# One f32 product with up to 128 stationary columns in place of four with 32 each

### Which function is being tuned?

```python
x = x + jnp.tanh(g_xattn[0]) * _L0_xattn_ref(_layernorm(x), ctx_768, ...)   # one head of 128
x = x + jnp.tanh(g_ffn[0]) * _L0_ffn_ref(_layernorm(x), ...)                # blockwise FP4, gate/up 352 wide, silu
x = x + jnp.tanh(g_xattn[1]) * _L1_xattn_ref(_layernorm(x), ctx_768, ...)   # 16 heads of 8, then W1, relu, W2
x = x + jnp.tanh(g_ffn[1]) * _L1_ffn_ref(_layernorm(x), ...)                # 8 experts, the best one for each token

query = jnp.einsum('bqi,ih->bqh', image_features, Wq) + bq                   # in _L0_xattn_ref
key = jnp.einsum('bkt,th->bkh', text_features, Wk) + bk
value = jnp.einsum('bkt,th->bkh', text_features, Wv) + bv
scores = jnp.einsum('bqh,bkh->bqk', query, key) * scale
attended = jnp.einsum('bqk,bkh->bqh', jax.nn.softmax(scores, axis=-1), value)
```

### What was edited?

The helper `mm4` goes, and its calls in the code (18 steps of each batch) call `mm` with the same operands. Nothing else is touched: same order, same waits, same tiles, same arithmetic type.

```diff
-        def mm4(o, l, r, start=True, stop=True):
-
-            for j in range(4):
-                last = nc.tensor.matmul(o[32 * j:32 * j + 32, :], l[:, 32 * j:32 * j + 32], r, start=start, stop=stop,
-                                        skip_group_check=True)
-            return last
-
...
-                mm4(psD[:, :], wk0[:, :], ctxT[:, :]).then_inc(*ape.step(b, "k0"))
+                mm(psD[:, :], wk0[:, :], ctxT[:, :]).then_inc(*ape.step(b, "k0"))
...
-                        last = mm4(psX[:, c * D:(c + 1) * D], ctxT[:, c * P:(c + 1) * P], w[:, :])
+                        last = mm(psX[:, c * D:(c + 1) * D], ctxT[:, c * P:(c + 1) * P], w[:, :])
...
-                    mm4(psD[:, :], q0T[:, t * P:(t + 1) * P], k0T[:, :]).then_inc(*ape.step(b, f"s{t}"))
+                    mm(psD[:, :], q0T[:, t * P:(t + 1) * P], k0T[:, :]).then_inc(*ape.step(b, f"s{t}"))
...
-                        last = mm4(psD[:, 0:D], p0T[:, c * P:(c + 1) * P], v0[:, c * D:(c + 1) * D], c == 0, c == NC - 1)
+                        last = mm(psD[:, 0:D], p0T[:, c * P:(c + 1) * P], v0[:, c * D:(c + 1) * D], c == 0, c == NC - 1)
...
-                    mm4(psG[:, 0:FI], xqT[:, t * P:(t + 1) * P], guT[:, 0:FI]).then_inc(*bpe.step(b, f"gate{t}"))
+                    mm(psG[:, 0:FI], xqT[:, t * P:(t + 1) * P], guT[:, 0:FI]).then_inc(*bpe.step(b, f"gate{t}"))
...
-                    last = mm4(psX[:, c * LQ:(c + 1) * LQ], ff_w1[:, c * D:(c + 1) * D], oT[:, :])
+                    last = mm(psX[:, c * LQ:(c + 1) * LQ], ff_w1[:, c * D:(c + 1) * D], oT[:, :])
```

More of the change, by code:

```diff
@@ L651, in _ @@
                 pe.wait_ge(*kv_act.after(b, "v0"))
-                mm4(psX[:, :], wk1[:, :], ctxT[:, :]).then_inc(*kv_pe.step(b, "k1"))
+                mm(psX[:, :], wk1[:, :], ctxT[:, :]).then_inc(*kv_pe.step(b, "k1"))
             for name, w in (("v0", wv0), ("v1", wv1)):
@@ L679, in _ @@
                 pe.wait_ge(*aact.after(b, "aT"))
-                mm4(psD[:, 0:LQ], wq0[:, :], lnT[:, :]).then_inc(*ape.step(b, "q0"))
+                mm(psD[:, 0:LQ], wq0[:, :], lnT[:, :]).then_inc(*ape.step(b, "q0"))
             for t in range(NT):
@@ L734, in _ @@
                     pe.wait_ge(*bdve.after(b, f"u{t}"))
-                    mm4(psG[:, 0:FI], xqT[:, t * P:(t + 1) * P], guT[:, FI:2 * FI]).then_inc(*bpe.step(b, f"up{t}"))
+                    mm(psG[:, 0:FI], xqT[:, t * P:(t + 1) * P], guT[:, FI:2 * FI]).then_inc(*bpe.step(b, f"up{t}"))
                 @step(f"hqT{t}")
@@ L751, in _ @@
                         w = min(P, FI - c * P)
-                        last = mm4(psG[:, 0:D], hqT[0:w, c * P:(c + 1) * P], downT[0:w, c * D:(c + 1) * D], c == 0, c == 2)
+                        last = mm(psG[:, 0:D], hqT[0:w, c * P:(c + 1) * P], downT[0:w, c * D:(c + 1) * D], c == 0, c == 2)
                     last.then_inc(*bpe.step(b, f"down{t}"))
@@ L762, in _ @@
                 pe.wait_ge(*bact.after(b, "cT"))
-                mm4(psG[:, 0:LQ], wq1[:, :], ln_cT[:, :]).then_inc(*bpe.step(b, "q1"))
+                mm(psG[:, 0:LQ], wq1[:, :], ln_cT[:, :]).then_inc(*bpe.step(b, "q1"))
             for g in range(NG):
@@ L876, in _ @@
                     for c in range(2):
-                        last = mm4(psX[:, t * D:(t + 1) * D], hT[:, c * LQ + t * P:c * LQ + (t + 1) * P], ff_w2[:, c, :],
+                        last = mm(psX[:, t * D:(t + 1) * D], hT[:, c * LQ + t * P:c * LQ + (t + 1) * P], ff_w2[:, c, :],
                                   c == 0, c == 1)
```

### Where does the old version spend its time?

How to read it: one execution, slowest core, us unless ns; L and a number is a source line. 1 busy time by engine, 2 the same in 40 slices (tenths; PEclk the granted TensorE clock), 3 DMA queues, 4 the chain that set the end, 5 groups by cost and what they waited for, 6 DMA issues and landing times.

```text
span 293.2 us, 7314 instructions
## 1 busy us (share of the span) xinstructions
PE 244.3 (83%) x2676; PEld 136.8 (47%) x2676; DVE 198.3 (68%) x521; ACT 159.8 (55%) x375; POOL 98.9 (34%) x224
## 2 busy tenths in 40 slices
PE   2147876666958999999999989999998989889993
PEld 1033541442324454545535655544544444379892
DVE  6854154863699999998989998789964115435542
ACT  2024465344423976676857878567867724046641
POOL 4030161553133632242616237012503021205554
PEclk9999999995799999999999999999999999999998
DMA  4575042365862069341031062312400010486640
GB/s 112 140 185 150 0 136 92 111 205 190 261 136 94 23 213 310 67 134 44 0 99 42 3 145 89 112 31 75 109 4 1 2 36 2 138 269 178 203 127 12
DMA packets 30112, 31.39 MB, mean 107 GB/s; under 512 B 5428, under 2 KB 25067, under 8 KB 30077
## 3 DMA queue, kind: packets, MB, share of 16 engines
q1 hardware_dynamic: 19693, 19.43, 24.5%
q10 hardware_dynamic: 9520, 9.90, 10.3%
q0 software_dynamic: 864, 1.59, 1.6%
HBM read 15.80 MB, written 15.42 MB: 106 GB/s over the span
## 4 chain that ended last, share of the span: by engine, by line
PE 65%; DVE 17%; ACT 8%; issue 5%; POOL 3%; POOLq 0%; ACTq 0%; DVEq 0%
PE psC L599 12%; PE psA L599 11%; PE psB L599 11%; PE psG L599 7%; PE psG L604 6%; PE psX L604 6%; PE psD L604 6%; DVE nmx L1500 4%; ACT pT L1177 2%; PE psX L854 2%; DVE ks L1629 1%; POOL rstd L1724 1%; PE psD L610 1%; POOL q_norm L1744 1%; DVE q_exp L1315 1%
## 5 line engine op out<-in xcount | busy, mean ns | idle before, releaser
L1500 DVE TENSOR_REDUCE nmx<-psB 128x1 f32<-128x512 f32 x128 | 82.0, 683 | 9.9 <-PE psB L599 9.3
L1177 ACT ACTIVATE pT<-psA 128x512 f32<-128x512 f32 x128 | 70.2, 598 | 10.1 <-PE psA L599 8.4
L599 PE MATMUL psB<-ks,qs 112*128 112x512 bf16 x128 | 42.8, 384 | 3.5 <-DVE nmx L1500 2.9
L599 PE MATMUL psA<-qs,ks 115*128 115x256 bf16 x256 | 43.7, 274 | 1.0 <-ACT pT L1177 0.4
L599 PE MATMUL psC<-pT,v_live 128*32 128x256 f32 x512 | 30.9, 382 | 0.7 <-ACT pT L1177 0.4
L599 PEld LDWEIGHTS psA<-qs,ks 115*128 115x128 bf16 x256 | 20.7, 98 | 22.3 <-ACT pT L1177 10.7
L1930 POOL DMA_INDIRECT out_rows<-pT x15 | 14.7, 983 | 24.6 <-DVE pT L1613 22.3
L599 PEld LDWEIGHTS psB<-ks,qs 112*128 112x128 bf16 x128 | 11.5, 97 | 23.6 <-DVE nmx L1500 15.1
L599 PEld LDWEIGHTS psC<-pT,v_live 128*32 128x32 f32 x512 | 15.3, 110 | 13.2 <-issue 4.0
L599 PE MATMUL psG<-k1p,onesb 128*128 128x512 bf16 x72 | 18.5, 380 | 1.4 <-issue 1.4
L1219 ACT ACTIVATE pT<-psA,b_tiles 128x128 f32<-128x128 f32 x32 | 9.1, 368 | 15.0 <-PE psA L599 15.0
(11 more groups left out here) (225 smaller groups left out, 470.7 us busy)
## 6 DMA issues: line engine op xcount, KB each, us to landing
row_dram<-blank ACTq DMA_DIRECT2D x13, 650.0 KB, 4.2
ks<-k_parts SPq DMA_DIRECT2D x16, 192.0 KB, 3.2
w1s<-in_L_ffn_W SPq DMA_DIRECT2D x11, 256.0 KB, 2.7
pT<-row_dram SPq DMA_DIRECT2D x15, 130.0 KB, 2.9
k_parts<-k1p SPq DMA_DIRECT2D x4, 384.0 KB, 2.7
qs<-q_parts SPq DMA_DIRECT2D x16, 96.0 KB, 3.4
k_parts<-k1p SPq DMA_DIRECT2D x4, 256.0 KB, 3.1
w1s<-in_L_ffn_W ACTq DMA_DIRECT2D x4, 256.0 KB, 4.0
```

What stands on the lines that cost most here:

```text
L599: return nc.tensor.matmul(o, l, r, start=start, stop=stop, **k)
L1177: nc.scalar.activation(pT[:, o:o + 512], psA[:, (i % 2) * 512:(i % 2) * 512 + 512], ACT.Exp).then_inc(*probs.step(b, f"e{g}_{i}"))
L1500: nc.vector.tensor_reduce(nmx[:, col:col + 1], psB[:, (i % 2) * 512:(i % 2) * 512 + 512], AX_X, ALU.max, negate=True).then_inc(*maxima.ste ...
```

### What were the times without the change?

| | before |
|---|---|
| median of three runs | 294.0 us |
| profiled execution: time, span | 294.97 us, 293.2 us |
| TensorE busy | 244.3 us (83%), 2676 MATMULs |
| weight loads busy | 136.8 us (47%), 2676 |
| VectorE busy | 198.3 us (68%) |
| ScalarE busy | 159.8 us (55%) |
| GpSimd busy | 98.9 us (34%) |
| chain that ended last: TensorE / VectorE / ScalarE / issue | 65% / 17% / 8% / 5% |
| of it the `mm4` line, on psG / psX / psD | 6% / 6% / 6% |

### Did it help?

The edit saved 1.0% of the run time.

| | before | after |
|---|---|---|
| median of four runs | 293.95 us (293.79 to 294.99) | 291.46 us (290.62 to 299.3) |
| ratio, with 95% interval | | 0.9898 (0.986 to 0.9936) |
| profiled execution: time, span | 294.97, 293.2 us | 291.81, 288.5 us |
| TensorE busy | 244.3 us, 2676 MATMULs | 237.2 us, 1761 MATMULs |
| weight loads busy | 136.8 us | 148.7 us |

The change makes the kernel 1.0% faster.

A forecast was written before the change was run, and what follows sets the result against it. TensorE was taken to set the pace from 88 to 172 us, with VectorE close behind. A gain of 3 us there and 0.5 us nearer the ends gave 290.5 us, 8 times in 10 between 286.5 and 294.5.

The forecast's parts named there:

- Where TensorE is the limit: From 88 to 172 us, several batches interleaving: TensorE sets the pace, busy 81.83 of 84.00 us, VectorE close behind at 77.99.
- Whole f32 products are as fast as quarters side by side: On TensorE: two whole MATMULs of 512 columns need about 0.89 us or less; eight quartered ones take 0.99.
- The price of a step: Each of 72 steps gives TensorE back 0.10 to 0.13 us, read as a price of going from whole to quartered operands.
- The number of steps: Some 35 of 72 steps lie in the busy stretch, worth about 35 x 0.12 = 4.2 us of TensorE.
- The discount for VectorE: In the busy stretch VectorE has only 6 us of room, so 3 us are counted of the 4.2.
- The steps nearer the ends: Steps waiting for other engines: first MATMUL starts 0.07 us later behind a full load, eating most gain; 0.5 us added.
- The way to the other side: Full loads not hidden outside the experts' stream: all 72 steps pay 0.07 us, switching price stays; 299 us; slower 0.12.

### Why the prediction came out right, and where a step of it missed

The forecast was 290.5 us, faster by over 0.5%; the changed kernel took 291.46 us where the kernel before took 293.95.

**The main cause.** The values steps are the 16 steps that compute the values of the 16-head attention; they are the same in all kernels and serve as marks. Between the first and the last of them TensorE sets the pace, and each change between products of 32 and of 128 stationary columns costs it time: about 0.14 us going in, and coming out 0.10 for a bf16 product and 0.19 for an f32 one. The change takes those switches away. With only the 28 of the 72 steps that lie behind the first values step issued whole, the kernel took 291.27 us, a ratio of 0.9881 (0.981 to 0.9952), as the full change with 0.9898 (0.986 to 0.9936); the time between the first and the last values step fell from 126.96 to 123.13 us, at a granted clock of 1.00. Putting one small product of 32 columns ahead of each whole step made the longest part of that stretch 80.60 us, longer than the 78.38 of the quartered kernel, where whole products alone take 75.77.

**Where TensorE is the limit.** The prediction put the gain into the busy stretch, 88 to 172 us, where several batches interleave. That held. From the second to the eleventh values step TensorE's busy time fell from 76.43 to 73.71 us with whole products there alone and the stretch from 78.38 to 75.77; its idle time stayed at 2.0 us.

**Whole f32 products are as fast as quarters side by side.** That held: a gate product takes 0.59 us of the chain whole, and 0.59 in quarters behind other quarters. Products with 512 columns, which the prediction put at 0.89 us or less, take 0.86 in the kernel with only those 28 steps whole.

**The price of a step, 0.10 to 0.13 us.** This step missed: the prediction read the price as that of the way into the quarters alone. The bf16 scores behind a quartered step were slow too, 0.54 us for four MATMULs where 0.44 is their time behind a whole step; that was not counted. Both prices make 0.24 us, but narrow neighbours share or inherit a switch, so that the average is smaller: 3.83 us over the 26 steps between the first and the last values step is 0.147 us each. That the average lies so near the forecast price is luck.

**The number of steps, some 35 between 88 and 172 us.** In the timeline of the kernel before there are 28 in that stretch: 7 ahead of the first values step and 21 behind it. The prediction had a quarter too many.

**The discount for VectorE, from 4.2 to 3 us.** Not needed: in the stretch of 75.77 us VectorE was busy for 69.32, and TensorE's idle time did not grow, though more of the chain of waits runs over VectorE than before (26.58 us for 10.44). The count that was too high and the discount offset each other. With all but the first seven steps whole, the 7 steps ahead of the first values step brought 0.43 us (14.11 us for 14.54 from the first of them to that mark) and the 21 behind it 2.87 (62.80 us for 65.67 up to the eighth values step): 3.3 us beside the 3 forecast for the stretch, in part by luck.

**The changed kernel itself.** Its profiled execution gained only 2.02 us between the first and the last values step, where the kernel with only the 28 later steps whole gained 3.83. It lost 0.48 us against that kernel behind the eleventh values step and 1.33 between the first and the second, at a wait that the other did not have. The chain of the changed kernel:

```profile
106.02 0.48 SPq L457
106.50 0.04 issue
106.54 5.76 DMA q_parts<-q1p
...
112.67 3.20 DMA qs<-nmT
115.87 0.05 issue
115.92 0.61 PE psA L599 x4
```

The store of a batch's query parts took 5.76 us (the medians of this tile's stores in this trace are 2.3 to 4.1), and the load behind it held TensorE idle for 1.16 us; from the first values step to the second it took 14.04 us, where the kernel with only the later steps whole took 12.71. How often that happens is not known from one trace.

**The steps nearer the ends, 0.5 us.** The prediction counted little here, since a full load would start the first MATMUL later behind a wait. One pair of rows fits: batch 1's v0, behind a wait of 0.67 us in both traces, takes 0.99 us up to the next product whole and 0.90 in quarters. What the prediction did not foresee is the clock. In the profiled execution 2.27 us came ahead of the first values step. TensorE rose to 2.4 GHz at about 23 us in place of 32, and batch 0's v1 product came 2.90 us sooner (30.66 us for 33.56); 0.63 of that was gone again by the first values step, with other stretches at the lower level in between (a granted clock of 0.68 before and 0.79 after from 64 to 80 us, of 1.00 and 0.76 from 80 to 94 us). The form of the first products is not the reason that the level rose sooner: with the first seven steps in quarters as before and all others whole, batch 0's transposes of the probabilities, which come behind the same quartered products, ran at the full level at 25.74 us (0.66 us for four), where before they ran at the lower one at 25.86 (1.12 us). With those seven alone whole, batch 0's k1 product still ran at the lower level at 26.87 us (1.92 us), and the ratio is 1.0023 (0.9993 to 1.0053); with all others whole it is 0.9856. And this part isn't needed for the measured time: with only the 28 later steps whole the first values step came at 106.14 us, no sooner than the 105.71 of the kernel before, and the kernel gained as much. What decides when the level rises stays open: 80 products added to the quartered kernel, which ended 4.05 us ahead of the first steps, did not hold it up, with a granted clock of 0.50 from 18.4 to 32 us.

**The way to the other side** (full loads, not hidden outside the experts' steady stream, with the price of switching left in place) did not come true where whole follows whole. In the kernel with only the later steps whole:

```profile
109.57 0.89 PE psX L599 x8
```

These eight MATMULs of a v step take 0.89 us, as the experts' do, and eight loads of 192 ns would take 1.54 one after the other. The Trainium skill, in "TensorE: Matmul & The Clock Gate", Part 3, says that a weight load is pulled ahead of running matmuls when its rows don't conflict or when it goes to the background weight buffer. The trace agrees, with 0.89 us for eight MATMULs, as long as the number of stationary columns stays. At a change of it about one load's time appeared, 0.10 us for bf16 and 0.19 for f32 (loads of 98 and 192 ns); that it is a load no longer hidden is not shown.

### What carries over to other kernels?

Where TensorE sets the pace, count the changes between narrow and full-width products in its order rather than the products: here one pair of changes costs about 0.24 us where bf16 work follows, and a small narrow product between f32 products 0.35 with its own time. Splitting a product of 128 stationary columns into four of 32 bought nothing here, and cost time where it stood alone among full-width ones; put narrow work next to other narrow work instead. When a step's price is read from the chain, read the piece behind it as well, since part of the price lies there.

### What was not expected of the hardware?

- The price of leaving narrow products depended on what followed: 0.10 us for bf16 scores (0.54 for 0.44), 0.19 to 0.20 for f32 products (1.05 for 0.86, 0.79 for 0.59).
- Two profiled executions that issue the same quartered products at the start got to 2.4 GHz at different times: with all but the first seven steps whole, TensorE ran at the full level by 25.74 us (and a product at 27.21 us took 1.95 us again, at the lower one, with a granted clock of 0.50 from 28 to 30 us), in the kernel before from about 32 us on. The first values step came at 103.74 and at 105.71 us.
- A burst of 80 bf16 products, 6.28 us long, got from 12 or 13 products in a microsecond up to 11 us to 22 from 12 us on, and did not carry that level over 4.05 us of idle time: the next steps ran at a granted clock of 0.50.
